# One record per edge: sources and small attributes joined in DRAM first, then read as one run per tile

**Profiler page.** The page is one execution under the profiler, slowest core; times in us unless marked ns, Lnnn a source line. Parts: engine busy times, 40 slices in busy tenths (PEclk is TensorE's granted clock), DMA queues, the critical chain, the costliest instruction groups (busy, mean ns, idle before and its releaser), DMA issues. The chain is left out here.

```text
span 3912.7 us, 24218 instructions
## 1 busy us (share of the span) xinstructions
PE 1804.5 (46%) x6337; PEld 1034.9 (26%) x6338; DVE 2216.7 (57%) x4773; ACT 612.5 (16%) x1634; POOL 2590.2 (66%) x2732
## 2 busy tenths in 40 slices
PE   0234432443210011776676676676343345544553
PEld 0222221222100000443454343454222223221221
DVE  5657664666432233786797786797565678111111
ACT  0122221222100000232222222222000001000000
POOL 0277755774477776777773777773777674677776
PEclk9856655666555555788787887787566566676776
DMA  2133324333122322222221223221334432122321
GB/s 52 53 93 90 95 69 64 95 81 78 49 56 55 54 56 50 53 56 54 53 56 32 56 60 55 56 58 37 105 105 104 90 108 76 49 53 52 53 53 44
DMA packets 139466, 255.16 MB, mean 65 GB/s; under 512 B 51672, under 2 KB 83907, under 8 KB 139322
## 3 DMA queue, kind: packets, MB, share of 16 engines
q0 software_dynamic: 98960, 233.47, 25.0%
q1 hardware_dynamic: 40362, 20.09, 1.9%
HBM read 236.81 MB, written 16.55 MB: 65 GB/s over the span
## 5 line engine op out<-in xcount | busy, mean ns | idle before, releaser
L1284 POOL DMA_INDIRECT rows<-convolution_rows,sources x850 | 815.8, 960 | 325.7 <-issue 255.7
L154 POOL DMA_INDIRECT rows<-second_rows,sources x425 | 401.3, 944 | 205.8 <-issue 129.2
L154 POOL DMA_INDIRECT rows<-attention_rows,sources x425 | 402.9, 948 | 200.3 <-issue 128.6
L706 POOL DMA_INDIRECT rows<-first_rows,source_rows x425 | 402.3, 947 | 182.2 <-issue 128.0
L154 POOL DMA_INDIRECT rows<-last_rows,sources x425 | 401.3, 944 | 170.4 <-issue 129.2
L1757 DVE TENSOR_TENSOR rows<-rows,edge_weights 128x1024 f32<-128x1024 f32 (+6 forms) x65 | 66.7, 1027 | 444.1 <-DMA rows<-last_rows,sources 442.2
L1310 PE MATMUL node<-one_over_count,messages 128*128 128x128 f32 x1700 | 282.1, 344 | 52.0 <-ACT messages L1367 52.0
L1144 DVE TENSOR_REDUCE acc<-rows 128x128 f32<-128x1792 f32 (+15 forms) x25 | 94.8, 3792 | 359.9 <-DMA rows<-second_rows,sources 359.9
L1310 PEld LDWEIGHTS node<-one_over_count,messages 128*128 128x128 f32 x1700 | 278.3, 259 | 76.3 <-ACT messages L1367 69.8
L1297 PE MATMUL message<-conv_edge_w,meta_T 128*128 128x512 f32 (+3 forms) x468 | 255.5, 631 | 83.8 <-DVE messages L1428 77.1
L1728 PE MATMUL edge_weights<-L_edge_w,meta_T 128*128 128x512 f32 (+3 forms) x234 | 160.7, 826 | 244.3 <-DVE rows L1757 241.3
(11 more groups left out here) (374 smaller groups left out, 3753.0 us busy)
## 6 DMA issues: line engine op xcount, KB each, us to landing
rows<-convolution_rows,sources POOLq DMA_INDIRECT x850, 2.5
rows<-first_rows,source_rows POOLq DMA_INDIRECT x425, 2.6
rows<-second_rows,sources POOLq DMA_INDIRECT x425, 2.5
rows<-attention_rows,sources POOLq DMA_INDIRECT x425, 2.8
rows<-last_rows,sources POOLq DMA_INDIRECT x425, 2.5
convolution_rows<-new_rows SPq DMA_DIRECT2D x50, 64.0 KB, 1.6
attention_rows<-new_rows SPq DMA_DIRECT2D x25, 128.0 KB
own_projection<-x_by_degree SPq DMA_DIRECT2D x1, 1700.0 KB, 9.5
```

Of the source, the lines that this page charges most:

```text
L154: nc.gpsimd.indirect_dma_start(out=G[:, at[t] + f - OFF[t], 0:width], out_offset=None, in_=table, in_offset=bass.IndirectOffsetOnAxis(ap=K ...
L706: nc.gpsimd.indirect_dma_start(out=G[:, at[t] + f - OFF[t], :], out_offset=None, in_=K.t0, in_offset=bass.IndirectOffsetOnAxis(ap=raw[:, f ...
L1284: nc.gpsimd.indirect_dma_start(out=G[:, uat[u] + k, :], out_offset=None, in_=K.tb[i], in_offset=bass.IndirectOffsetOnAxis(ap=K.idx[:, f0 + ...
```

**Timings so far.**

| what | value |
|---|---|
| median of 3 runs | 3913.66 us (3909.62 to 3914.83) |
| the profiled execution | 3915.15 us, span 3912.7 us |
| POOL busy | 2590.2 us, 66%, 2732 instructions |
| DVE busy | 2216.7 us, 57%, 4773 instructions |
| PE busy | 1804.5 us, 46% |
| ACT busy | 612.5 us, 16% |
| row gathers of the attention layer, first and last start | 213.6 and 939.5 us |
| DMA | 255.16 MB, mean 65 GB/s |

**Reference program.**

```python
h = jnp.maximum(_layernorm(x, axis=-1), 0.0)
# layer 0, attention over 4 heads
h = jnp.einsum('nd,hdf->nhf', x, W)
alpha = jax.nn.leaky_relu(a_src[src] + a_dst[dst], 0.2)        # a softmax per destination follows
msgs = h[src] * alpha[:, :, None]
out = jax.ops.segment_sum(msgs, dst, num_segments=n) + bias[None]
# layer 1
edge_agg = jax.ops.segment_sum(edge_attr_128 @ We + be, dst, num_segments=num_nodes)
neigh = jax.ops.segment_sum(x_comb[src], dst, num_segments=num_nodes)
# layer 2, twice: m = concatenate([x[dst], x[src], edge_attr_4]) @ w1 ..., then attention
# layer 3: msg = (x @ W)[src] * (edge_attr_16 @ edge_w), summed by destination
```

**Patch.**

- In `constants`, all sources and small attributes are loaded edge by edge, joined in SBUF into records of 32 floats (4-wide attributes, a one, the pad mark, low and high part of the source, 16-wide attributes), and stored to DRAM (`K.rec`).
- In `attention_layer`, one indirect DMA per tile reads a run of these records. TensorE transposes them where they landed; ScalarE's joining copies and VectorE's pad mark per unit go.
- The 128-wide attributes come in parts of up to 24 slots (26 parts, 48 before), all of a tile's parts issued after its last unit but one. Their ring has 38 slots (25 before) in a buffer of its own, the ring of row slots 67 (60 before).
- In `count_and_sort`, the low one-hots are kept in a ring of four batches; before, all had a place.

```diff
-PW = 12
+PW = 24
+REC = 32
+W_PAD, W_LO, W_HI = 5, 6, 7
...
         @block.scalar
         def _(ac):
+            ac.wait_ge(s_rv, 1)
+                ac.dma_start(es[:, 0:EJ], A["src"][0:EJ * P].rearrange("(p j) -> p j", p=P)).then_inc(s_src, 16)
...
+                for to, a in ((e4, A["edge_attr_4"]), (e16, A["edge_attr_16"])):
+                    ac.dma_start(to[:, 0:EJ, :], a[0:EJ * P, :].rearrange("(p j) d -> p j d", p=P)).then_inc(s_ea, 16)
...
+            ac.wait_ge(s_ea, 64)
+            nc.scalar.copy(Z[:, :, 8:24], e16[:, :, :])
+            nc.scalar.copy(Z[:, :, 0:4], e4[:, :, :]).then_inc(s_ra, 1)
+            ac.wait_ge(s_ra, 1)
+            ac.wait_ge(s_rv, 2)
+            ac.dma_start(K.rec[0:EJ * P, :].rearrange("(p j) w -> p j w", p=P), Z[:, 0:EJ, :]).then_inc(K.s_rec, 16)
...
             ac.wait_ge(s_w, loads[0])
...
+            link(nc.vector.memset(Z[:, :, 4:8], 0.0))
+            link(nc.vector.memset(Z[:, :, 4:5], 1.0))
+            link(nc.vector.memset(Z[:, :, 24:REC], 0.0))
+            ve.wait_ge(s_src, 32)
+            link(nc.vector.tensor_scalar(eh[:, 0, :], es[:, :], P - 1, None, ALU.bitwise_and))
+            link(nc.vector.tensor_scalar(eh[:, 1, :], es[:, :], 7, None, ALU.arith_shift_right))
+            link(nc.vector.tensor_copy(Z[:, :, W_LO], eh[:, 0, :]))
+            nc.vector.tensor_copy(Z[:, :, W_HI], eh[:, 1, :]).then_inc(s_rv, 1)
...
-    HB = 20
+    HB, HR = 20, 4
...
+            for k, (a, b) in enumerate(batches):
+                if k >= HR:
+                    ve.wait_ge(s_use, k - HR + 1)
...
             po.wait_ge(s_sc, 16 * TILES)
+            po.wait_ge(K.s_rec, 32)
...
-    ROOM = 60
+    ROOM, PROOM = 67, 38
...
-    pat, pneed = ring([n for _, _, n in PARTS], 25)
+    pat, pneed = ring([n for _, _, n in PARTS], PROOM)
...
-                    po.wait_ge(s_meta, TILE_UNITS[t - RT][-1] + 1)
-                for k, (to, of, w) in enumerate(((src, A["src"].rearrange("(x a) -> x a", a=1), 1),
-                                                 (a4, flat["edge_attr_4"], 4), (a16, flat["edge_attr_16"], 16))):
-                    nc.gpsimd.indirect_dma_start(
-                        out=to[:, t % RT, 0:n * w], out_offset=None, in_=of,
-                        in_offset=bass.IndirectOffsetOnAxis(ap=fi[:, k, t:t + 1], axis=0)).then_inc(s_run[t % RT], 16)
+                    po.wait_ge(s_pt, TILE_UNITS[t - RT][-1] + 1)
+                nc.gpsimd.indirect_dma_start(
+                    out=R[:, t % RT, 0:SLOTS[t], :].rearrange("p k w -> p (k w)"), out_offset=None, in_=runs_of,
+                    in_offset=bass.IndirectOffsetOnAxis(ap=fi[:, 0, t:t + 1], axis=0)).then_inc(s_run[t % RT], 16)
...
-                    if parts:
-                        attributes(parts.pop(0))
+                    if u == TILE_UNITS[t][-2]:
+                        for i in TILE_PARTS[t]:
+                            attributes(i)
...
-                    if u >= 2:
-                        ve.wait_ge(s_pt, u - 1)
-                    nc.vector.tensor_scalar(meta[:, u % 2, 0:n, 5], mask[:, f0:f0 + n], 0.0, None,
-                                            ALU.is_equal).then_inc(s_pad, 1)
...
-                    ac.wait_ge(s_run[t % RT], RUNS[t])
-                    ac.wait_ge(s_pad, u + 1)
-                    nc.scalar.copy(meta[:, u % 2, 0:n, 0:4], a4[:, t % RT, 4 * k:4 * (k + n)].rearrange("p (k w) -> p k w", w=4))
-                    nc.scalar.copy(meta[:, u % 2, 0:n, 8:24],
-                                   a16[:, t % RT, 16 * k:16 * (k + n)].rearrange("p (k w) -> p k w", w=16)).then_inc(s_meta, 1)
...
-                    pe.wait_ge(s_meta, u + 1)
-                    if u >= 2:
-                        pe.wait_ge(s_tc, u - 1)
+                    if u:
+                        pe.wait_ge(s_tc, u)
...
             attention_layer(nc, B, A, K)
+            nc.clear_and_free_semaphores([K.s_rec])
+            nc.all_engine_barrier()
+            K.X = B.sb("X", [P, TILES, XW])
```

More of the change, by code:

```diff
@@ L193, in constants @@
     s_bd, s_pad = B.sem("blocks_zeroed"), B.sem("pad_rows_stored")
+    s_src, s_ea, s_rv, s_ra = B.sem("sources_loaded"), B.sem("attributes_loaded"), B.sem("sources_joined"), B.sem("records_joined")
     K.ident = B.sb("ident", [P, P])
@@ L217, in constants @@
     K.bde = B.sb("logit_edge_w", [P, 4, 8])
+    Z = B.sb("records", [P, EC1, REC], ctx=K.setup)
     with ExitStack() as ph:
+        es = B.sb("edge_src", [P, EC1], I32, ph)
+        eh = B.sb("src_halves", [P, 2, EC1], I32, ph)
+        e4 = B.sb("edge_a4", [P, EC1, 4], F32, ph)
+        e16 = B.sb("edge_a16", [P, EC1, 16], F32, ph)
         att = B.sb("att", [P, 2, D], ctx=ph)
@@ L300, in _ @@
         def _(ac):
+            ac.wait_ge(s_rv, 1)
+            with nc.allow_non_contiguous_dma(reason="last column of the edges"):
+                ac.dma_start(es[:, 0:EJ], A["src"][0:EJ * P].rearrange("(p j) -> p j", p=P)).then_inc(s_src, 16)
+                ac.dma_start(es[0:TAIL, EJ:EC1], A["src"][EJ * P:E].rearrange("(p j) -> p j", j=1)).then_inc(s_src, 16)
+                for to, a in ((e4, A["edge_attr_4"]), (e16, A["edge_attr_16"])):
+                    ac.dma_start(to[:, 0:EJ, :], a[0:EJ * P, :].rearrange("(p j) d -> p j d", p=P)).then_inc(s_ea, 16)
+                    ac.dma_start(to[0:TAIL, EJ:EC1, :], a[EJ * P:E, :].rearrange("(p j) d -> p j d", j=1)).then_inc(s_ea, 16)
+            ac.wait_ge(s_ea, 64)
[4 more added lines that the diff above has]
+            ac.dma_start(K.rec[0:EJ * P, :].rearrange("(p j) w -> p j w", p=P), Z[:, 0:EJ, :]).then_inc(K.s_rec, 16)
+            ac.dma_start(K.rec[EJ * P:E, :].rearrange("(p j) w -> p j w", j=1), Z[0:TAIL, EJ:EC1, :]).then_inc(K.s_rec, 16)
             ac.wait_ge(s_w, loads[0])
@@ L306, in vector @@
         def vector(ve, link):
+            nc.vector.memset(es[:, EJ:EC1], 0)
+            nc.vector.memset(e4[:, EJ:EC1, :], 0.0)
+            nc.vector.memset(e16[:, EJ:EC1, :], 0.0).then_inc(s_rv, 1)
             for t, v in ((K.ident, 0.0), (K.trib, 1.0), (K.onesb, 1.0)):
@@ L371, in count_and_sort @@
 def count_and_sort(nc, B, A, K):
-    s_in, s_oh, s_hist, s_v = B.sem("edges_loaded"), B.sem("onehots_made"), B.sem("counted"), B.sem("sort_chain")
+    s_in, s_oh, s_use, s_v = B.sem("edges_loaded"), B.sem("onehots_made"), B.sem("onehots_counted"), B.sem("sort_chain")
     s_r1, s_pre, s_ov, s_q = B.sem("class_counts"), B.sem("prefix_made"), B.sem("overflow_counted"), B.sem("places_made")
@@ L385, in count_and_sort @@
         dhi = B.sb("dst_high", [P, EC1], BF16, ph)
-        lo1 = B.sb("dst_low_onehot", [P, EC1, P], BF16, ph)
+        lo1 = B.sb("dst_low_onehot", [P, HR, HB, P], BF16, ph)
         hi1 = B.sb("dst_high_onehot", [P, EC1, TILES], BF16, ph)
@@ L476, in _ @@
                                          bc(K.iotab[:, 0:TILES].unsqueeze(1), [P, EC1, TILES]), ALU.is_equal))
-            for a, b in batches:
-                nc.vector.tensor_tensor(lo1[:, a:b, :], bc(dlo[:, a:b].unsqueeze(2), [P, b - a, P]),
+            for k, (a, b) in enumerate(batches):
+                if k >= HR:
+                    ve.wait_ge(s_use, k - HR + 1)
+                nc.vector.tensor_tensor(lo1[:, k % HR, 0:b - a, :], bc(dlo[:, a:b].unsqueeze(2), [P, b - a, P]),
                                         bc(K.iotab[:, :].unsqueeze(1), [P, b - a, P]), ALU.is_equal).then_inc(s_oh, 1)
@@ L492, in _ @@
                                            op0=ALU.mult, op1=ALU.mult).then_inc(s_ln, 1)
-            ve.wait_ge(s_hist, 1)
+            ve.wait_ge(s_use, len(batches))
             link(nc.vector.tensor_copy(deg[:, :], pc))
@@ L550, in _ @@
                 for j in range(a, b):
-                    m = nc.tensor.matmul(pc, lo1[:, j, :], hi1[:, j, :], start=j == 0, stop=j == EC1 - 1)
-            m.then_inc(s_hist, 1)
+                    m = nc.tensor.matmul(pc, lo1[:, k % HR, j - a, :], hi1[:, j, :], start=j == 0, stop=j == EC1 - 1)
+                m.then_inc(s_use, 1)
             pe.wait_ge(s_r1, 1)
@@ L608, in attention_layer @@
     s_sp, s_oh, s_lk, s_sel = B.sem("sources_spread"), B.sem("onehots_made"), B.sem("looked_up"), B.sem("places_selected")
-    s_pad, s_meta, s_pt, s_tc = B.sem("pads_marked"), B.sem("meta_joined"), B.sem("meta_transposed"), B.sem("meta_kept")
+    s_pt, s_tc = B.sem("records_transposed"), B.sem("transposes_kept")
     s_msk, s_agg = B.sem("attributes_masked"), B.sem("attributes_summed")
@@ L618, in attention_layer @@
         end = B.sb("end_of_run", [P, TILES], F32, ph)
[L619 to L622, removed]
+        fi = B.sb("first_index", [P, 1 + 2, TILES], I32, ph)
+        R = B.sb("runs", [P, RT, max(SLOTS), REC], F32, ph)
         raw = B.sb("source_rows", [P, S], I32, ph)
         mask = B.sb("mask", [P, S], F32, ph)
-        half = B.sb("source_halves", [P, 2, max(SLOTS)], I32, ph)
+        full = B.sb("source_ids", [P, max(SLOTS)], F32, ph)
         slo = B.sb("source_low", [P, 2, max(SLOTS)], BF16, ph)
@@ L631, in attention_layer @@
```

(68 more changed lines are left out.)

**Estimate beforehand.** POOL was taken to pace the attention layer before, VectorE to bound it after the change. The terms -80 (layer) + 15 (new loads) + 2 (barrier) = -63 us gave 3851 us, 3815 to 3895 in 8 of 10 cases.

**After the run.** The kernel now needs 0.77% more time.

| | before | after |
|---|---|---|
| median | 3911.64 us | 3941.45 us |
| ratio, with its 95% interval | | 1.0077 (1.0063 to 1.009) |
| profiled execution, span | 3915.15, 3912.7 us | 3941.36, 3936.9 us |
| first and last row gather of the attention layer | 213.6, 939.5 us | 226.2, 942.7 us |
| first row gather of the next phase | 1017.0 us | 1047.1 us |

A forecast was written before the change was run, and what follows sets the result against it.

The forecast's parts named there:

- The 80 us: Attention layer: forecast to get about 80 us shorter, with VectorE bounding it then.
- POOL sets the pace: Attention layer: POOL works nearly all of the 726 us of its gathers; 72 fewer issues of 1.25 us save 90 us.
- VectorE's slack of 73 us: Attention layer: VectorE's waits for rows (11.3 us) and through ScalarE's masks (61.6 us), all a faster POOL can give it.
- The 10 us from less work on VectorE: Attention layer: fewer partial sums and no pad marks per unit give VectorE perhaps 10 us more.
- Its way to a slower end: 38-slot ring makes POOL wait in about 12 tiles, up to 8.7 us each, and loads cost 43 us: 3973 us.
- The 15 us: Start: about 4.2 MB of new loads, mostly beside the weight loads, cost 15 us; alone they would take 43 us.
- The store of the records: Start: the 6.4 MB store has the almost idle queues of the sort, with no cost in the sum.
- 30 us of POOL's wait: Attention layer: 67 slots hold the tiles of 24 and 41 together, saving some 30 of POOL's 54.2 us wait.
- The one-hot ring of four batches: Sort: the small ring costs nothing, as VectorE's batches are longer than TensorE's use of them.
- the 2 us given to the barrier: The one extra barrier costs 2 us.

**Why the prediction was wrong.**

The prediction was 3851 us, 63 us faster: 80 us from the attention layer, less 15 for the start and 2 for a barrier. Measured is 3941 us, 30 us slower.

The 80 us did not come because POOL's issues were not what the layer waited for: VectorE's loop over the tiles was. The 30 us are lost in two places, the start (the first tile's output is 11.1 us late) and the tile with 41 slots (26.5 us more); behind that tile 13.1 us are won back. Below, tile 11 is the one with 24 slots, tile 12 the one with 41 and tile 13 the one with 22; they are worked one after the other.

**The step that failed: "POOL sets the pace."** It rested on POOL's gathers following each other with hardly a gap for 726 us. That was nearly true and did not show the pace. In the kernel before, a tile of 17 slots took POOL 17 rows + 3 runs + 2 parts = 22 issues of 1.25 us, 27.5 us; VectorE went from one such tile's logits to the next one's in 28.1 us. The last row of tiles 6 and 7 on POOL, then their logits on VectorE:

```profile
371.15 0.95 POOL L706 DMA_INDIRECT rows<-first_rows,source_rows  x1 [0.30 <-issue]
...
398.67 0.94 POOL L706 DMA_INDIRECT rows<-first_rows,source_rows  x1 [0.30 <-issue]
```

```profile
381.69 0.23 DVE L793 TENSOR_TENSOR logits<-rows,own_projection 128x68 f32<-128x68 f32 x1
...
409.76 0.23 DVE L793 TENSOR_TENSOR logits<-rows,own_projection 128x68 f32<-128x68 f32 x1
```

Two loops of nearly the same length ran side by side, and the change shortened the shorter one. POOL did run ahead: in the kernel before, VectorE started the logits of tiles 2 to 10 between 10 and 13 us after the tile's last row was issued; after the change 16 to 28 us, and up to 40 us later on. Nothing came of the lead. With 50 issues, 62 us, taken out of the old kernel and its attention layer otherwise left alone, it got only 11.5 us faster, and from the output of the first tile to that of the ninth it kept its 210 us. With 87 us of VectorE's sums left out of the changed kernel, it got 94.8 us faster. The Trainium skill, Perfetto Trace Analysis, section Identifying the Most-Contended Engine, takes the engine of highest occupancy as the bottleneck to optimize first. Here POOL was busiest in the layer before, 510 us of 727 against VectorE's 461, and the measurement decides against that rule for this layer.

**VectorE's slack of 73 us was not there.** I added ScalarE's 61.6 us of waits for attributes and 11.3 us for rows and took them as spread over the layer and as owed to POOL's pace. Of these, 43.1 us (six waits between 569 and 670 us) and 11.0 us lay at the 41-slot tile and the one behind it. There VectorE has to wait for POOL's 41 rows (41 x 1.25 = 51 us), which the change does not shorten.

**The 10 us from less work on VectorE did not come.** The pad marks (12.3 us in the layer before) are gone, but VectorE's wait for TensorE's spread grew from 131.3 to 145.8 us over the layer, which fits their having stood in the shadow of that wait; they were not tried alone. The partial sums of a 17-slot tile, 2.74 + 1.23 + 0.29 us, became one sum of 3.79 us. From the first tile's output to the ninth's VectorE was busy 143.7 us, 150.3 before, but it waited 3.1 us more for the spread and 4.8 us more for ScalarE's masks, and the stretch took 210.6 us, 210.5 before. So the pace was that of VectorE together with the engines it waits for, and not every microsecond taken from VectorE counts.

**What made it slower: two things.** The first is the 41-slot tile. Its wide attributes, issued behind the fifth of its six units and in two parts (24 + 17 slots) that do not fit the ring of 38 together, put 39 us in series between the 40th of its 41 rows and the logits; the interval from tile 10's output to tile 11's, in which this lies, went from 80.7 to 107.2 us. Issuing the same two parts after the first and third unit brought it to 79.4 us and the kernel from 3941.45 to 3913.27 us. That undoes the loss and no more: even then the layer, from the first tile's output to the last, was only 10 us shorter than before (682 us, 692 before), where 80 had been forecast. The prediction had read neither the order of issue nor the fit of the two parts. Its way to a slower end did name the ring of 38, but as a wait in some 12 tiles; it was mostly one wait of 23.3 us in one tile, of 38.1 in all.

The second is the start. The prediction gave it 15 us; the weights came 18.5 us late, and with the first phases changed alone the kernel took 19.4 us more (3928.14 us). In the changed kernel 11.1 us of that are left at the first tile's output, as six run issues fewer, 7.5 us, stand ahead of the first gather. The size was near by luck. The 15 us stood for the new loads, which had been set against the 67 to 97 GB/s of the weight loads before; in the changed kernel the DMA moved up to 427 GB/s while they ran, and 6 of the 18.5 us are left for them. The store of the records, counted as nothing because it would run in the idle time of the sort, was issued at 23.6 us, amid the weight loads, and held the weights back by 12.5 us: with it issued behind the weights the kernel took 3929.03 us, 12.4 us less.

**What was right or too small:** 67 slots for rows were counted as 30 us of POOL's wait. That wait grew, from 54.2 to 68.4 us: tile 12 still had to wait for tile 11, because the ring places tile 11 at slot 22 to 46 and restarts at 0 for the 42 places of tile 12, which overlap these. POOL, further ahead of VectorE than before, waited 49.3 us at this point, 28.0 before. The gain came one tile later, where POOL's wait fell from 25.3 to 2.6 us: 13.1 us from before to after; going back to 60 slots in the changed kernel cost 16.8 us (3958.27 us). The one-hot ring of four batches cost nothing (TensorE's waits for the one-hots were 57.9 us before and 57.8 after, and VectorE shows no wait for a free batch). The way from the last tile to the next gather took 1.9 us more, near the 2 us given to the barrier; with the first phases changed alone it took 1.1 us more.

Not settled: the 4.1 us lost between the outputs of tiles 8 and 10 were not tried alone. The trace has VectorE waiting 4.6 us for the masks of the whole 24-slot part of tile 11; before, with parts of 12, it waited 1.9 and 0.8 us there. The changed kernel's span is only 24.2 us longer though it is 30.1 us behind after the first layer; the 6 us in the later phases, which the diff does not touch, were not followed up. The profiled execution of before was itself 3.5 us above its median. And no kernel had both repairs, the parts of the 41-slot tile issued early and the store behind the weights. Put together from the two runs it would come near 3941 - 28 - 12 = 3901 us, some 10 us below before; that is an estimate.

**What to carry to other kernels.**

An engine that never waits is not thereby the one that sets the pace: compare the interval at which each engine finishes one tile. Here the two agreed within a microsecond (27.5 and 28.1 us), and taking 62 us of work from the busier engine brought 12 us. Leave out the suspected work in an otherwise unchanged kernel before building the change. When loads are merged into larger ones, look at the largest tile first: what was fetched piece by piece behind other work may become a serial chain of load, mask and sum. And a bulk transfer that nobody awaits soon should be issued behind the small loads that somebody awaits now.

**What the runs showed of the hardware.**

A store in large pieces held back loads in small ones. In the first 100 us of the changed kernel ScalarE's queue moved 10.6 MB in 960 packets of the profile, 11 KB each, and the queue of the weights 5.08 MB in 9370, 542 bytes each; with the store issued beside them the weights were there 12.5 us later than with it behind them. From 24 to 47 us the store moved 6.40 MB in 225 packets, and the queue of the weights 0.67 MB in 1476; with the store behind the weights, this queue moved 1.60 MB in the same 23 us. The Trainium skill, DMA: Bandwidth & Descriptors, section Queues, rings and completion order, says that each DMA engine goes round the queues that have work, a packet of descriptors at a time. The two runs agree with that as far as they go: both queues moved on at the same time, and the one of small pieces had the smaller share of the bytes. How many pieces make a turn they do not show.

VectorE's strided reads of the records where they landed (one float in 32) cost nothing to speak of: the two casts take 231 and 210 ns in the mean, and took 250 and 182 ns from packed halves.
